# Audio tower: decisions of the tree ahead of the sorting, four masked copies for 12 places, and the branch at the end

### Which function is being tuned?

```python
h = conv(x)                                          # 16 taps, 64 -> 64 channels, 735 samples a row
h = h + fc(rnn(rnn(layernorm(h))))                   # two tanh layers of 256, W_hh h at each step
x = layernorm(h); current = 0                        # a tree of depth 7, 255 nodes, for each token
for _ in range(8):
    score = x . w1s[current] + b1s[current]          # kept: all_logits, all_nodes
    current = current * 2 + (score > 0) + 1
path_weights = gelu(abs(logits))                     # exact gelu
out = sum_i (x @ w2s[node_i] + b2s[node_i]) * path_weights[i]
h = h + out
```

### What was edited?

The last layer, the layer norm and the scores go in batches of two token tiles. Two batches of the last layer and the scores of one of them go between steps of the third pass, with VectorE's part in the gaps behind `low()`. The seven top nodes under each group are scored there as well, for all tokens and ahead of the sorting, so that a token carries a one-hot of 8 buckets (three more levels) through the sorting, together with its bias rows: matmul `comb` adds the node biases. Four masked copies a chunk (two pairs) take the place of ten: the levels under the buckets need two and four places, so there are 12 places, made in 75 matmuls a slot tile (36 of 64 columns, 36 of 128). The scores of the 12 places are taken from the masked copies chunk by chunk, VectorE decides the last two levels and sets the others to zero, ScalarE takes the absolute value and the gelu. Slot tiles 2, 5 and 8 are summed by VectorE, six by GpSimd. All `stay_awake` calls behind the convolution's start are gone. The branch is behind the outputs, and its body holds a second copy of the whole end. `w2` is laid out on chip by level (`BLOCK_AT`), and 28 + 32 small transfers lay out the biases.

```diff
@@ constants @@
-POOL_SUMS = (0, 1, 2, 3, 4, 5, 7)
-DVE_SUMS = tuple(i for i in range(SLOT_TILES) if i not in POOL_SUMS)
-WQ = 8
-W2_WHOLE = 2
+POOL_SUMS = (0, 1, 3, 4, 6, 7)
+SIDES, COPIES = 2, 4
+BUCKETS = SIDES * COPIES
+DECIDED = 2 ** (TOP + 1) - 1
+PLACES, A_PLACES = 12, 6
+UNMASKED = TOP + 1
...
+BATCHES = ((1, 2), (3, 4), (0, 5))
+ORDER = [t for batch in BATCHES for t in batch]
+FC_AT, TURNED_AT, SCORED_AT = (38, 43), (42, None), (44, None)
+ROWS_GAPS = (((39, 0), (39, 1), (40, 0), (40, 1), (41, 0), (41, 1)), ((44, 0), (44, 1), (45, 1)))
...
-PLACES = 16
-KEEPS = 3
-AWAKE = [6, 4, 3, 7, 9, 0, 2]
+KEEPS = 2
+WEIGHED = 3
+UNSORT_LAG = 2
@@ helpers, run on GpSimd for two batches and on VectorE for the last @@
+        def choose_group(eng, link, s, batch, by):
+            js = places_of(batch)
+            link(eng.tensor_tensor(way_a[:, js, :, 0], ones_h[:, 0:1].unsqueeze(2).broadcast_to([P, 2, ABOVE]),
+                                   way_a[:, js, :, 1], ALU.subtract))
+            eng.tensor_tensor(group[:, js, :].rearrange("p t (a b) -> p t a b", b=2),
+                              way_a[:, js, 0, :].unsqueeze(3).broadcast_to([P, 2, 2, 2]), way_a[:, js, 1:, :],
+                              ALU.mult).then_inc(s[f"group_by_{by}"], 1)
+        def choose_bucket(eng, link, s, batch, by):
+            js = places_of(batch)
+            at = slice(js.start * GROUPS, js.stop * GROUPS)
+            link(eng.tensor_tensor(way_g[:, at, :, 0], ones_h[:, 0:1].unsqueeze(2).broadcast_to([P, 2 * GROUPS, DECIDED]),
+                                   way_g[:, at, :, 1], ALU.subtract))
+            link(eng.tensor_tensor(in_2[:, at, :], group[:, js, :].rearrange("p t g -> p (t g)").unsqueeze(2).broadcast_to(
+                [P, 2 * GROUPS, 2]), way_g[:, at, 0, :], ALU.mult))
+            link(eng.tensor_tensor(in_4[:, at, :].rearrange("p t (a b) -> p t a b", b=2),
+                                   in_2[:, at, :].unsqueeze(3).broadcast_to([P, 2 * GROUPS, 2, 2]),
+                                   way_g[:, at, 1:3, :], ALU.mult))
+            link(eng.tensor_tensor(in_8[:, at, :].rearrange("p t (a b) -> p t a b", b=2),
+                                   in_4[:, at, :].unsqueeze(3).broadcast_to([P, 2 * GROUPS, 4, 2]),
+                                   way_g[:, at, 3:, :], ALU.mult))
...
+        def choose_places(eng, link, s, c):
+            js = slice(c * CHUNK, (c + 1) * CHUNK)
+            four, five = sc[:, js, A_PLACES:A_PLACES + 2], sc[:, js, A_PLACES + 2:].rearrange("p i (b a) -> p i b a", b=2)
+            one = ones_f[:, :]
+            eng.tensor_tensor(way_4[:, js, 0], one.broadcast_to([P, CHUNK]), way_4[:, js, 1], ALU.subtract)
+            link(eng.tensor_tensor(way_5[:, js, 0, :], one.unsqueeze(2).broadcast_to([P, CHUNK, 2]), way_5[:, js, 1, :],
+                                   ALU.subtract))
+            link(eng.tensor_tensor(way_5[:, js, :, :], way_5[:, js, :, :],
+                                   way_4[:, js, :].unsqueeze(2).broadcast_to([P, CHUNK, 2, 2]), ALU.mult))
+            eng.tensor_copy(picked[:, js, 0:A_PLACES], sc[:, js, 0:A_PLACES])
+            eng.tensor_tensor(picked[:, js, A_PLACES:A_PLACES + 2], four, way_4[:, js, :], ALU.mult)
+            eng.tensor_tensor(picked[:, js, A_PLACES + 2:].rearrange("p i (b a) -> p i b a", b=2), five,
+                              way_5[:, js, :, :], ALU.mult).then_inc(s["picked_ready"], 1)
@@ SyncE: loads @@
-            for g, part in enumerate(w2_parts):
-                sp.dma_start(w2_f[:, part, :], w2[:, part, :]).then_inc(s_w2load[g], 16)
+            for dup in range(2):
+                sp.dma_start(w2t_f[dup * CH:(dup + 1) * CH, :, :], w2_top).then_inc(s_w2top, 16)
...
+            node_bias_rows(slice(0, B_COLS), b2_rows)
+            with nc.allow_non_contiguous_dma(reason="a bias of each node"):
+                node_bias_rows(slice(B_COLS, B_PLACE), b1_rows)
+            sp.wait_ge(s_bp, 1)
             for half in range(2):
-                tiles = slice(half * TILES // 2, (half + 1) * TILES // 2)
-                sp.wait_ge(s_out, half + 1)
+                for place in range(PLACES):
+                    sp.dma_start(comb[CH + 32 * half:CH + 32 * half + BUCKETS, place, :],
+                                 b_parts[place * BUCKETS:(place + 1) * BUCKETS, half, :]).then_inc(s_comb, 16)
@@ GpSimd: sums of the products @@
             for j, i in enumerate(POOL_SUMS):
-                pool.wait_ge(s_weighed, j + 1)
-                half = BANK_PLACES
-                pool.tensor_tensor(summed[:, :, :], weighed[:, i % 2, 0:half, :], weighed[:, i % 2, half:, :],
-                                   ALU.add).then_inc(s_halved, 1)
-                pool.wait_ge(s_halved, j + 1)
-                while half > 1:
-                    half //= 2
-                    link(pool.tensor_tensor(summed[:, 0:half, :], summed[:, 0:half, :], summed[:, half:2 * half, :],
-                                            ALU.add))
-                pool.wait_ge(s_b2c, i // CHUNK + 1)
-                link(pool.tensor_tensor(summed[:, 0, :], summed[:, 0, :], y_bias[:, i, :], ALU.add))
+                pool.wait_ge(s["weighed_ready"], 2 * i + 2)
+                half = A_PLACES
+                first = pool.tensor_tensor(summed[:, :, :], weighed[:, i % WEIGHED, 0:half, :],
+                                           weighed[:, i % WEIGHED, half:, :], ALU.add)
+                first.then_inc(s["summed_once"], 1)
+                pool.wait_ge(s["summed_once"], j + 1)
+                link(pool.tensor_tensor(summed[:, 0:3, :], summed[:, 0:3, :], summed[:, 3:6, :], ALU.add))
+                link(pool.tensor_tensor(summed[:, 0, :], summed[:, 0, :], summed[:, 1, :], ALU.add))
+                link(pool.tensor_tensor(summed[:, 0, :], summed[:, 0, :], summed[:, 2, :], ALU.add))
@@ VectorE: gaps of the recurrence and the tree @@
+            def sorted_rows(s, c):
+                here = slice(c * CSLOTS, (c + 1) * CSLOTS)
+                dve.wait_ge(s["sorted_done"], c + 1)
+                v.tensor_copy(xb[:, here], p_sort[c][:, 512:512 + CSLOTS]).then_inc(s["xb_ready"], 1)
+                for side in range(SIDES):
+                    last = v.tensor_copy(xs[side * CH:(side + 1) * CH, 1, here], p_sort[c][0:CH, 512:512 + CSLOTS])
+                last.then_inc(s["xs_low_ready"], 1)
+                dve.wait_ge(s["xs_low_ready"], c + 1)
+            def mask_x(s, c, q):
+                if q == 0:
+                    dve.wait_ge(s["xs_high_ready"], c + 1)
+                n = 2 * c + q
+                dve.wait_ge(s["keep_ready"], n + 1)
+                v.tensor_tensor(x_mask[c][:, 2 * q:2 * q + 2, :, :],
+                                xs[:, :, c * CSLOTS:(c + 1) * CSLOTS].unsqueeze(1).broadcast_to([P, 2, 2, CSLOTS]),
+                                keep[:, n % KEEPS, :, :].unsqueeze(2).broadcast_to([P, 2, 2, CSLOTS]),
+                                ALU.mult).then_inc(s["x_masked"], 1)
+            def weigh(s, run, i, half):
+                if half == 0:
+                    if i % CHUNK == 0:
+                        dve.wait_ge(s["coef_ready"], i // CHUNK + 1)
+                    if run == 0 and i - WEIGHED in POOL_SUMS:
+                        dve.wait_ge(s["summed_once"], POOL_SUMS.index(i - WEIGHED) + 1)
+                dve.wait_ge(s["y_done"], 2 * i + half + 1)
+                here = slice(half * A_PLACES, (half + 1) * A_PLACES)
+                v.tensor_tensor(weighed[:, i % WEIGHED, here, :],
+                                p_y[i % 2][:, half * 512:half * 512 + A_PLACES * CH].rearrange("p (s c) -> p s c", c=CH),
+                                coef[:, i, here].unsqueeze(2).broadcast_to([P, A_PLACES, CH]),
+                                ALU.mult).then_inc(s["weighed_ready"], 1)
...
+            def gather(s, run):
+                for j in range(TILES):
+                    bring(s, 0, j)
+                    slot_tile_groups(s, j)
+                if run == 0:
+                    dve.wait_ge(s_count, 1)
+                    v.tensor_scalar(more[0:1, 0:1], p_agree, P * 2 * KH * (SEG - 1) - 0.5, float(SEG),
+                                    ALU.is_lt, ALU.mult).then_inc(s_more, 1)
+                for j in range(TILES):
+                    bring(s, 1, j)
+                sorted_rows(s, 0)
+                for j in range(TILES):
+                    bring(s, 2, j)
+                mask_x(s, 0, 0)
+                mask_x(s, 0, 1)
+                sorted_rows(s, 1)
+                sorted_rows(s, 2)
+            def chosen_on_vector(s, c):
+                path_ways(s, c)
+                dve.wait_ge(s["path_ways_ready"], c + 1)
+                choose_places(v, link, s, c)
+                dve.wait_ge(s["gelu_done"], c + 1)
+                coefficients(v, s, c)
+            gather(s, 0)
+            for i in range(SLOT_TILES):
+                bring_back(s, i)
+                if i % CHUNK and i < 2 * CHUNK:
```

(248 more changed lines are left out.)

937 lines of the change are left out of this document (436 added, 501 removed).

### Where does the old version spend its time?

One profiled execution on the slowest core, in us unless ns is written; L12 is line 12 of the kernel. 1 busy time (PEld: TensorE's weight loads), 2 busy tenths in 40 slices (PEclk: granted clock), 3 DMA queues, 4 the chain that ended last, 5 costly groups with the idle time before them and its releaser, 6 DMA issues.

```text
span 152.7 us, 5554 instructions; the slowest of 8 cores (144.4 to 152.7 us)
## 1 busy us (share of the span) xinstructions
PE 128.2 (84%) x2282; PEld 96.7 (63%) x2282; DVE 104.3 (68%) x278; ACT 55.6 (36%) x186; POOL 53.7 (35%) x118
## 2 busy tenths in 40 slices
PE   5949249979999999860899987999999999995981
PEld 5939139869999898750353542243667677884671
DVE  2395769968878888446529669845438986749762
ACT  3536025656666666510022636422226435000000
POOL 7240289830000000000300003000737998988830
PEclk9999955999999999997589999555589999999689
DMA  4795989700000000000000000000000000000001
GB/s 36 185 281 112 276 214 321 256 10 4 4 4 4 4 4 4 4 4 9 4 4 0 0 0 0 4 0 0 0 0 4 0 2 4 0 4 0 0 4 52
DMA packets 4099, 6.96 MB, mean 46 GB/s; under 512 B 1511, under 2 KB 2728, under 8 KB 4072
## 3 DMA queue, kind: packets, MB, share of 16 engines
q1 hardware_dynamic: 3674, 6.56, 16.4%
q10 hardware_dynamic: 398, 0.01, 0.1%
HBM read 6.36 MB, written 0.20 MB: 43 GB/s over the span
## 4 chain that ended last, share of the span: by engine, by line
PE 71%; DVE 13%; issue 7%; DMA 4%; ACT 1%; POOL 1%; SPq 1%; DVEq 0%; POOLq 0%
PE pairs L992 58%; PE bank L992 11%; DMA early<-x_dram 4%; DVE total L836 2%; POOL rs L436 1%; DVE early L833 1%; DVE xp L582 1%; DVE x_p L529 1%; DVE mask L758 1%; DVE bits L752 1%; PE bank L1263 1%; ACT h_hi L908 1%; DVE stats L562 1%; DVE total L841 1%; PE pairs L1140 1%
## 5 line engine op out<-in xcount | busy, mean ns | idle before, releaser
L992 PE MATMUL pairs<-h_hi,w_hi 128*128 128x49 f16 x492 | 34.9, 188 | 0.5 <-issue 0.5
L992 PE MATMUL pairs<-w_p,w_f 128*128 x270 | 30.5, 275 | 0.0
L992 PEld LDWEIGHTS pairs<-w_p,w_f 128*128 128x128 f16 x270 | 23.5, 108 | 6.9 <-issue 3.6
L992 PEld LDWEIGHTS pairs<-h_hi,w_hi 128*128 128x128 f16 x492 | 26.2, 99 | 2.3 <-ACT h_hi L908 0.9
L908 ACT ACTIVATE h_hi<-pairs 128x98 f16<-128x98 f32 x82 | 19.7, 256 | 18.1 <-PE pairs L992 17.9
L992 PE MATMUL pairs<-h_hi,w_lo 128*128 128x49 f16 x324 | 26.0, 183 | 0.3 <-issue 0.3
L992 PE MATMUL pairs<-h_lo,w_hi 128*128 128x49 f16 x324 | 23.6, 184 | 0.9 <-issue 0.8
L783 DVE TENSOR_TENSOR w_f<-xs,keep 128x1536 f16<-128x1536 f16 x15 | 15.8, 1073 | 7.0 <-ACT keep L950 7.0
L595 DVE TENSOR_TENSOR h_lo<-h_f,h_hi 128x98 f16<-128x98 f32 x52 | 13.6, 262 | 8.2 <-ACT h_f L910 7.4
L992 PEld LDWEIGHTS pairs<-h_lo,w_hi 128*128 128x128 f16 x324 | 18.0, 96 | 1.6 <-issue 1.0
L992 PEld LDWEIGHTS pairs<-h_hi,w_lo 128*128 128x128 f16 x324 | 18.6, 96 | 0.5 <-issue 0.4
(11 more groups left out here) (194 smaller groups left out, 231.9 us busy)
## 6 DMA issues: line engine op xcount, KB each, us to landing
w_f<-w_dram SPq DMA_DIRECT2D x4, 512.0 KB, 11.3
w_f<-w_dram SPq DMA_DIRECT2D x4, 480.0 KB, 10.3
early<-taps_dram SPq DMA_DIRECT2D x2, 256.0 KB, 6.1
early<-weights_dram SPq DMA_DIRECT2D x1, 512.0 KB, 8.3
early<-weights_dram SPq DMA_DIRECT2D x1, 384.0 KB, 7.7
early<-x_dram SPq DMA_DIRECT2D x2, 187.5 KB, 5.3
early<-weights_dram SPq DMA_DIRECT2D x1, 195.5 KB, 8.4
w2t_f<-w_top_dram SPq DMA_DIRECT2D x1, 192.0 KB, 4.1
```

The lines of the kernel that those rows point to most:

```text
L992: return mm(z, w, x, start=start, stop=True, skip_group_check=True)
```

### How fast was the old version?

| what | value |
|---|---|
| median of 3 runs | 156.3 us (155.71 to 156.67) |
| the profiled execution: its own time | 154.47 us |
| the profiled execution: span of the slowest core (core 2) | 152.7 us (cores 144.4 to 152.7) |
| mean granted TensorE clock, by core | 0.887 to 0.941; core 2: 0.888 |
| busy on core 2 | PE 128.2, DVE 104.3, ACT 55.6, POOL 53.7 us |
| chain of waits, core 2: last recurrence matmuls end | 65.85 us |
| first products of a slot tile start | 99.0 us |
| last products end | 146.6 us |

### What happened to the run time?

Run time went up by 8.0%.

The changed kernel took 168.6 us (median of 10 runs, 167.35 to 170.38) beside 156.3 us (155.02 to 157.38) for the kernel before: ratio 1.080, 95% interval 1.074 to 1.086. It is slower by 8%, where about 7% less was forecast. The profiled execution took 169.28 us, with spans of 163.0 to 167.6 us.

What follows compares the result with a forecast made beforehand. TensorE was to bound the recurrence, and TensorE with VectorE the tree. First products at 88 us, nine tiles 44, clock 4 and tail 6 gave a span of 142 us, a time of 145 us, range 135 to 154.

Steps and rivals of the forecast that it cites:

- The price of a slot tile: In the tree: 4.7 us a tile on TensorE, some 4.9 us with VectorE, 44 us for nine tiles.
- The top, bias and score matmuls: In the tree, on TensorE: 0.8 us of a slot tile's 4.7 us.
- VectorE: In the tree: copy to token order, weighings, masks, choice of places and sums load VectorE about 4.2 us a tile.
- The middle: Between recurrence and tree: branch, node masks and bits leave the chain; first products at 88 us in place of 99.
- The recurrence: In the recurrence, bound by TensorE: about 80 added matmuls at 27 ns each, about 2 us more.
- The clock: At the products' start: without the fillers TensorE's clock is likely at half, 4 us more.
- The sum: Whole kernel: 88 + 44 + 4 + 6 gives a span of 142 us, a time of about 145 us.
- The strongest way to the other side: In the tree: VectorE's stops keep TensorE's clock at half, over 8 us a tile, about 162 us; slower had 0.12.

### Why was the prediction wrong?

**The main cause.** The changed kernel is slower because its tree is made of 72 narrow matmuls a slot tile and 12 masked score matmuls of 12 columns, in place of 33 wider ones, and about every second of them needs a register instruction for an address computed from the tile's group. With each tile's group a constant in place of the number read from the sorting (which leaves out the choice of the group's weights), the register instructions were gone and the matmuls stayed: the changed kernel took 141.7 us in place of 168.6, 9% less than the kernel before, and its tree 38 in place of 65 us. The same edit in the kernel before moved it from 156.3 to 155.0 us, within the spread of its runs. There 18 matmuls of 256 columns took 2.14 us with the register instructions and 2.14 without, 0.12 us each: they cover the register work. A matmul of 12 or 64 columns takes 25 to 29 ns, and the next weight load came 95 ns behind the start of a register instruction.

Point by point:

- **The price of a slot tile: the step that failed.** The prediction put a slot tile at 4.7 us on TensorE and 4.9 us with VectorE; the stretch of nine tiles, up to the last bringing back, was 66.3 us, 7.4 a tile. Without register instructions it was 39.8 us, 4.4 a tile. So the price by columns was a little high, and the term for the register instructions, about 3 us a tile, stood at nothing. I took the 0.76 us of 12 narrower matmuls with four computed offsets in the kernel before as a price that held the register work. It held none: such a block takes 0.76 us with constant addresses too, and only 0 to 4 register instructions start inside it. In the changed kernel 22 to 24 start inside each block of 36 products of 128 columns at full clock, and the block took 3.1 to 3.3 us, where the prediction had 2.1 and constant addresses gave 1.95. The top, bias and score matmuls were put at 0.8 us a tile together. The 13 score matmuls alone took 1.1 us with register instructions and 0.3 without.
- **VectorE.** It was put at 4.2 us a tile and was busy for 3.3. It did not set the pace.
- **The middle: the right mechanism, somewhat oversized.** Taking the branch, the masks of 63 nodes and the bits out of the chain was to bring the first products from 99 to 88 us, with 2 us given to the recurrence: 13 us out of the middle. The stretch from the recurrence to the first products fell from 31.9 to 21.3 us, by 10.6. From the last bringing back to the end, where the branch now stands, it takes 1.6 us more than before; the branch had cost 4.87 us in the middle.
- **The recurrence: undersized.** The prediction added 2 us, for about 80 matmuls of 27 ns. The trace has 42 added matmuls between the recurrence's, which makes 1.1 us at that price; its precise part, the steps with low parts, grew by 1.7 us (33.9 to 35.6, medians of the cores' lengths). So the size of the term was about right and its working was not. But the precise part also began 3.9 us later, and I had given nothing for that. ScalarE's wait for a load of tree weights is part of it: TensorE waited 3.4 us behind it on two cores. Taking it away won 0.9 us, within the spread. The first convolution rows also came 1.8 us later. What delayed those is open; the changed kernel moves 8906 DMA packets where the kernel before moves 4099, most of the added ones small (28 transfers of bias rows and 24, not 32, into `comb` are new), and whether they delay the rows was not tried.
- **The clock: wrong place, little effect.** I expected the products to begin at half clock (1.2 GHz), 4 us. They began at full clock (2.4 GHz), and fell to half in or just behind each score block, for 3.4 to 6.8 us, three times. With the register instructions gone the clock stayed at full over the whole tree, with the same matmuls. So the low clock followed from the thin stream. It cost little: the 36 products of 128 columns behind a score block took 3.7 us where they lay wholly at half clock, and 3.1 to 3.3 at full. The score matmuls took the same at both levels: twelve of them, the same ones, took 0.85 us from the first start to the last on core 3 at half clock and on core 0 at full. Windows over them (start:end, length, busy us and instructions of PE, PEld, DVE, ACT, POOL, the granted clock, DMA share, GB/s), core 3 and then core 0:

```profile
120.90:121.80 0.90, 0.90 (x13) 0.86 (x12) 0.00 (x0) 0.00 (x0) 0.00 (x0) 0.50 0.00 0
116.50:117.40 0.90, 0.90 (x12) 0.84 (x12) 0.00 (x0) 0.00 (x0) 0.00 (x0) 1.00 0.00 0
```

  The Trainium skill, page "TensorE: Matmul & The Clock Gate", Part 1, states that the sequencer keeps its own 1.2 GHz whatever the array does. By that rule register work costs the same at both levels of the clock, and the score matmuls, paced by it, agree.
- **The sum.** On the slowest core the first products came at 96.5 us where 88 was forecast, the nine tiles took 63.9 us to the last product's end where 44 and 4 for the clock were, and the rest 7.2 where 6 was. The kernel with constant groups took 141.7 us, near the forecast of 145, but that nearness is luck: there too the products began over 8 us late, and the tiles took 37.3 us where 48 was forecast.
- **The strongest way to the other side** was named as narrow matmuls at half clock, over 8 us a tile, 162 us. It had the right matmuls and nearly the size, and the wrong mechanism: 7.4 us a tile came at a mean clock of 0.87 to 0.90.

The busy time of TensorE does not show this: register instructions are not counted, and PE shows 64.57 of 65.00 us with them and 38.00 of 38.00 without. The Trainium skill, page "Perfetto Trace Analysis", section "Identifying the Most-Contended Engine", says that matmul busy time is a bad measure on TensorE and weight-load busy time a better one. The runs agree: weight loads were busy for 83% of the tree (54.09 of 65.00) with register instructions and 95% (36.24 of 38.00) without.

### What carries over to other kernels?

Price a stream of matmuls by two clocks: its columns, and the instructions that the sequencer handles between them. A computed address that changes with every matmul or two was free under 256 columns (2.14 us for 18 matmuls either way), cost about half as much again under 64 and 128 (4.6 to 5.3 us for 3.2), and tripled the time under 12 (78 ns for 25). When many narrow matmuls are to replace a few wide ones, try the change with constant addresses first: the difference between the two is what the addressing costs.

### What did the runs show of the hardware?

- In the tree of the changed kernel a register instruction on TensorE's queue took 46 ns in the records (median), and the next weight load started 95 ns behind its start (median). Matmuls of 12, 49 and 64 columns without one took 25, 27 and 29 ns each, all with a weight load of 128x128: columns hardly matter at those widths.
- The nine blocks of 36 matmuls of 64 columns, on the slowest core of the changed kernel, took 1.02 us where 7 or 8 register instructions started inside the block, and 1.3 to 1.8 us where 9 to 14 did. Only the first were as fast as with constant groups (1.02 us). All blocks have the same program, so the missing ones had run ahead of the block. What lets them run ahead was not tried; the two fastest blocks began behind a short gap between loads (0.16 us).
- TensorE stopped for 2.6 us at 35.8 us, in the middle of matmuls that wait for nothing that the profile shows, on the slowest core of the changed kernel. The kernel before has like stops of 1.2 to 2.0 us on five cores, from 30.1 to 32.3 us on. Their cause is open.
